# A three-stage fp32 block on one core: the rounded part of W1 by ScalarE for batches 1 to 7, its remainder as a VectorE stage of its own, and new instruction orders

### Which function is being tuned?

```python
def ffn(x):                                        # Bx=4, Sx=1024, D=128, H=512, all fp32
    lt = x[:, 1:17, :]                             # 16 tokens of the batch itself
    even, odd = lt[:, ::2, :], lt[:, 1::2, :]
    m1 = (even[:, :4, :, None] * odd[:, :4, None, :]).reshape(Bx, H, D)
    m2 = (even[:, 4:, :, None] * odd[:, 4:, None, :]).reshape(Bx, D, H)
    h = gelu(einsum('bsd,hd->bsh', x, W1) + scale * einsum('bsd,bhd->bsh', x, m1) + b1)   # exact gelu
    return einsum('bsh,oh->bso', h, W2) + scale * einsum('bsh,boh->bso', h, m2) + b2

x = x + 0.5 * ffn(layernorm(x))
x = x + linear_attention(layernorm(x))             # 16 heads of 8, exp feature map, kv summed over all tokens
x = x + 0.5 * ffn(layernorm(x))
```

### What was edited?

Stage w1 no longer rounds and subtracts for batches 1 to 7: it ends with its four L522 instructions. The rounding to w1h becomes a stage w1h of ACT, and the subtraction a stage w1l of DVE. Batch 0 keeps its four interleaved triples on DVE. The waits are the same ones, split over the engines: ACT waits for the four w1r and for the old place of w1h to be free, DVE waits for w1h. All of ORDER except SP's list is written anew; warm_up.0.1 now follows warm_up.0.0 at the start.

```diff
     "act": (
-        "load.0 norm.0 turn.0 norm.1 up.0.0 up.0.1 turn.1 up.0.2 up.0.3 norm.2 up.1.0 up.1.1 up.1.2 up.1.3 turn.2 "
+        "norm.0 turn.0 norm.1 load.0 turn.1 up.0.0 up.0.1 norm.2 up.0.2 up.0.3 turn.2 up.1.0 up.1.1 up.1.2 up.1.3 "
...
+                if stage == "w1h":
+                    act.wait_ge(s_w1r, LORA * (i + 1))
+                    wait(act, s_u, HB * PER_B * (i - 1))
+                    act.activation(w1h[:, i % 2], flat(w1r[:]), ACT.Copy).then_inc(s_w1h, LORA)
...
-                        dve.wait_ge(s_w1r, LORA * i + mine[-1] + 1)
-                        wait(dve, s_u, HB * PER_B * (i - 1))
-                        dve.tensor_copy(w1h[:, i % 2, part], flat(w1r[:])[:, part]).then_inc(s_w1h, LORA // blocks)
-                        dve.wait_ge(s_w1h, LORA * i + mine[-1] + 1)
-                        dve.tensor_tensor(w1l[:, i % 2, part], flat(w1r[:])[:, part],
-                                          w1h[:, i % 2, part].bitcast(F32), ALU.subtract).then_inc(s_w1, LORA // blocks)
+                        if i == 0:
+                            dve.wait_ge(s_w1r, mine[-1] + 1)
+                            dve.tensor_copy(w1h[:, 0, part], flat(w1r[:])[:, part]).then_inc(s_w1h, 1)
+                            dve.wait_ge(s_w1h, mine[-1] + 1)
+                            dve.tensor_tensor(w1l[:, 0, part], flat(w1r[:])[:, part],
+                                              w1h[:, 0, part].bitcast(F32), ALU.subtract).then_inc(s_w1, 1)
+                if stage == "w1l":
+                    dve.wait_ge(s_w1h, LORA * (i + 1))
+                    dve.tensor_tensor(w1l[:, i % 2], flat(w1r[:]), w1h[:, i % 2].bitcast(F32), ALU.subtract).then_inc(s_w1, LORA)
```

### Where does the old version spend its time?

One profiled execution on the slowest core, in us unless ns is written; L12 is line 12 of the kernel. 1 busy time (PEld: TensorE's weight loads), 2 busy tenths in 40 slices (PEclk: granted clock), 3 DMA queues, 4 the chain that ended last, 5 costly groups with the idle time before them and its releaser, 6 DMA issues. The chain is left out here.

```text
span 177.8 us, 3436 instructions
## 1 busy us (share of the span) xinstructions
PE 167.9 (94%) x1123; PEld 149.9 (84%) x1123; DVE 134.9 (76%) x451; ACT 120.0 (67%) x234; POOL 68.4 (38%) x84
## 2 busy tenths in 40 slices
PE   6699999999999999989998999999999995999993
PEld 6486997899899899878887898889898994989993
DVE  0679998977798938799998999998798695192111
ACT  3458896768869879679875488975776627474510
POOL 4222952707592179412226444022292394000000
PEclk9969999999999999999999999999999999999999
DMA  4990303003000000000000003030003001813204
GB/s 85 329 265 3 101 24 118 0 6 115 5 2 0 6 0 4 0 0 0 0 2 0 4 4 118 6 118 2 0 6 118 0 4 53 243 34 84 59 7 116
DMA packets 17025, 9.06 MB, mean 51 GB/s; under 512 B 1024, under 2 KB 16624, under 8 KB 17008
## 3 DMA queue, kind: packets, MB, share of 16 engines
q1 hardware_dynamic: 16432, 8.52, 17.0%
q10 hardware_dynamic: 576, 0.33, 0.6%
HBM read 6.69 MB, written 2.15 MB: 50 GB/s over the span
## 5 line engine op out<-in xcount | busy, mean ns | idle before, releaser
L681 PEld LDWEIGHTS quad<-w2e,gl 128*128 128x128 f32 x496 | 59.1, 192 | 1.9
L681 PE MATMUL quad<-w2e,gl 128*128 128x128 f32 x496 | 59.5, 275 | 0.0
L408 ACT ACTIVATE gl<-quad,cols 128x512 f32<-128x512 f32 x64 | 43.3, 687 | 20.9 <-PE quad L667 16.5
L384 ACT ACTIVATE xn<-X,nmr,rstd 128x128 f32<-128x128 f32 x64 | 26.1, 484 | 7.8 <-DVE nmr L475 7.8
L665 PE MATMUL quad<-xh,w1h 128*128 128x512 f32 x64 | 28.5, 446 | 2.7 <-ACT gl L408 2.1
L326 POOL TENSOR_TENSOR rstd<-veps,mhalf 128x4 f32<-128x4 f32 x16 | 16.1, 1014 | 26.9 <-DVE veps L121 26.9
L667 PE MATMUL quad<-xh,w1l 128*128 128x512 f32 x64 | 25.3, 395 | 0.0
L666 PE MATMUL quad<-xl,w1h 128*128 128x512 f32 x64 | 25.3, 395 | 0.0
L346 POOL TENSOR_TENSOR X<-X,b2h 128x512 f32<-128x512 f32 x16 | 20.4, 1297 | 1.1 <-DVE b2h L484 1.1
L357 POOL TENSOR_TENSOR qn<-qk,zr 128x512 f32<-128x512 f32 x8 | 8.7, 1083 | 29.4 <-DVE zr L587 24.8
L557 DVE TENSOR_TENSOR X<-quad,X 128x512 f32<-128x512 f32 (+1 forms) x16 | 10.7, 668 | 11.1 <-PE quad L681 11.1
(11 more groups left out here) (94 smaller groups left out, 279.5 us busy)
## 6 DMA issues: line engine op xcount, KB each, us to landing
ev<-token_rows SPq DMA_DIRECT2D x7, 512.0 KB, 3.7
X<-in_x_dram SPq DMA_DIRECT2D x7, 256.0 KB, 5.7
out_dram<-X SPq DMA_DIRECT2D x7, 256.0 KB, 3.5
w1t<-in_w1t_dram SPq DMA_DIRECT2D x1, 256.0 KB, 4.7
w2n<-in_w2t_dram ACTq DMA_DIRECT2D x1, 256.0 KB, 4.9
wa<-in_wa_dram SPq DMA_DIRECT2D x1, 256.0 KB, 6.0
out_dram<-X SPq DMA_DIRECT2D x2, 128.0 KB, 2.1
X<-in_x_dram SPq DMA_DIRECT2D x1, 128.0 KB, 3.5
```

The costliest lines, as they stand in the source:

```text
L384: act.activation(xn[:, i % XN, n], X[:, xslot(i), n], ACT.Identity, bias=nmr[:, i, n:n + 1], scale=rstd[:, i, n:n + 1]).then_inc(s_xn, 1)
L408: act.activation(gl[:, f % 2, j], ps_h[j % 2], ACT.Gelu, bias=cols[:, j:j + 1]).then_inc(s_gelu, 1)
L681: ins = pe.matmul(y[:, n * P:(n + 1) * P], gl[:, f % 2, j, n * P:(n + 1) * P], w2e[:, f // PER_B % 2, j], start=(j == 0), stop=(j == HB - 1))
```

### How fast was the old version?

| what | us |
|---|---|
| median of 3 runs (lowest, highest) | 182.41 (180.42, 182.43) |
| the profiled execution | 179.85 |
| its span, first to last instruction | 177.8 |
| PE busy | 167.9 |
| DVE busy | 134.9 |
| ACT busy | 120.0 |
| POOL busy | 68.4 |

### What happened to the run time?

Run time went down by 2.9%.

| | us |
|---|---|
| before, median of 4 runs (lowest, highest) | 181.41 (180.21, 182.43) |
| after, median of 4 runs (lowest, highest) | 176.12 (175.93, 176.57) |
| ratio, 95% interval | 0.971 [0.963, 0.980] |
| profiled execution: before, after | 179.85, 175.93 |
| its span: before, after | 177.8, 174.2 |

The kernel became faster by 2.9%.

The account below looks back on a forecast made before the run. PE bounds the kernel, busy 167.9 of 177.8 us, with DVE also full in the attention. Start +0.3, attention -0.9, second layer -2.1 sum to -2.7, put on the median 182.41: 179.7 us, range 176.9 to 183.0.

Parts of the forecast that it names:

- The start: Start up to up.1 and turn.2: up.1.0 at 17.4 to 17.95, same work 0.2 to 0.8 us later, taken as +0.3.
- the clock: Rival: idle time between select and turn.1 drops PE to 1.2 GHz for up.0, 1.4 us more, 181.1; chance 0.07.
- The attention: Attention up to up.8.2: four unread multiplications and the wait for mo go, gelu.8.0 ends at 116.9; -0.9 us.
- DVE bounds this stretch, and not all arrives: Step for the attention: of 1.4 us saved on PE only part arrives, because DVE bounds there.
- what DVE saves matters only where PE waits for DVE: Opening claim for the whole kernel: time saved on DVE counts only at PE's waits for DVE; no size of its own.
- The second layer: Near 146 to 150: norm.14 comes ahead of w1.6, biases no longer hold w2.6, PE's gelu wait goes; -2.1 us.
- Putting the saving on the median: Final step: -2.7 us taken from the runs' median 182.41, 2.56 above the profiled execution's 179.85, giving 179.7.
- ACT becomes the bound: Rival: w1h delays gelus PE needs at w1h.3, w1h.5, w1h.7, losing 1.8 of 2.7 us; 181.5; chance 0.14.
- The port: Rival: a POOL bias holds DVE's w1l.5, so PE waits 0.4 to 0.6 us; 180.2; chance 0.08.
- w1h.7: Rival: w1h.7 waits for a late w1.7 and delays chunk 13's gelus on ACT, 4.7 us, 184.4; chance 0.10.
- What the crossing could cost: Handing w1r to ACT and w1h back to DVE: 0 to +2 us, 0.3 at each of seven.
- The lower bound of the unknown terms: Best case of the start, attention, second layer and crossing bounds with all on one side, stated as -4.4 us.

Follow-up runs that it names:

- the code alone: The changed code (cast on ACT, subtraction w1l right behind w1 on DVE) in the kernel before's stage orders: 183.68 us, ratio 1.015 to before.
- the order alone: The changed kernel's orders with the cast put back on DVE ahead of w1l, no w1h on ACT: 178.51 us, ratio 0.986 to before.

### Why was the prediction wrong, point by point?

**The profiled pair.** The span fell by 3.6 us and the time by 3.9, where the sum was -2.7. At up.8.2 the start and the attention had won 1.50 us, foretold net 0.6; from there to the end another 2.1, foretold 2.1; the time outside the span fell from 2.05 to 1.73, 0.3 that no row foretold. This part goes with the cast: 1.7 to 1.8 us lie outside the span in every run of after and of the five other kernels with the cast on ACT, the code alone among them, and 2.0 to 2.1 in every run of before and of the six others with the cast on DVE, the order alone among them. Why, no row shows.

**The start: right.** up.1.0 was put at 17.4 to 17.95 and stands at 17.35; PE has done the same work at 21.99 instead of 21.86, +0.1 against +0.3. The clock stayed at 2.4 GHz, worth some 0.4 to 0.6 us by the version without the four multiplications, inside the stated spread. The rival "the clock" didn't come about.

**The attention: right mechanism, the term mis-sized.** It gave about -1.6, against -0.9. The step that failed is "DVE bounds this stretch, and not all arrives". Of the multiplications alone all of it arrived, 1.1 us. feat.7.1 was put at 113.7, the table load at 114.9 and the end of gelu.8.0 at 116.9; feat.7.1 ended at 113.1, the load came at 114.09, and so the gelu ended near 116.1. DVE's row ran ahead of the walk. What it owes to the missing casts the order alone shows: put back at every batch, they make PE 1.8 us later by up.8.0. The sentence that what DVE saves matters only where PE waits for DVE went by PE's waits in before; in the new order, with DVE's row longer, PE comes later by steps that before's list of waits doesn't show. Which of them the walk placed too late stays open.

**The second layer: right.** The wait is gone by what the text named, POOL's biases and the place of norm.14; each suffices alone. The mark "w2.6 takes 1.5" came out at 1.48, and behind 20 us PE has no wait over 0.5. w1.7 began at 148.48, foretold 149.2.

**Putting the saving on the median: wrong, and the largest miss.** The prediction took the 2.56 us between the profiled execution and the median as something that stays, and added it to the new time. It was the distance of the upper level, and that hangs on the very wait that the change removes: 18 runs of before's order with norm.14 early or the biases late have no upper level, and in the two upper executions that were traced the clock falls behind the wait. The four runs of after lie together: their median is 0.19 above the profiled execution. Of the 3.6 us between forecast and result, 2.4 are this (2.56 - 0.19) and 1.2 the sum (3.9 - 2.7). The step could have been doubted from what there was: the three runs, 180.42, 182.41 and 182.43, already were two levels, and the drop to 0.50 behind 1.70 us of idle time at the start stood beside a wait of 1.9 at 147. The price of the wait was 2.1 us at full clock and about 4 in the executions with the drop.

**The rivals.** "ACT becomes the bound" did not come: ACT took 0.63 for a w1h, and PE's waits for gelu are 0.5 in all. "The port" is real and was missed by 0.13 us at w1l.5. "w1h.7" had its cover, as foretold, and a larger one than foretold. What the crossing could cost was bounded at 2 us; the code in an order that leaves no room for it cost some 1.5 to 2.5.

**Two sums.** The lower bound of the unknown terms adds up to -4.2 (+0.2 - 0.6 - 1.4 - 2.4), not to -4.4. And the price of "the clock", 1.4 us, is that of two quarters of up.0, not four: in before the second one alone lasts from 13.87 to 14.59, and at half the clock each would lose as much again. Neither bears on the result.

### What carries over to other kernels?

Look at the single runs and their mean clock before a saving is put on a median: two levels with nothing between are two things that the program does, and a wait of some 2 us of PE may be what sets the upper one, so that its price can be the wait and a slower clock behind it. Work that goes to another engine pays only in an order that leaves other work at each crossing; the same edit cost some 1.5 to 2.5 us in one order and gave 2.4 in another. Savings can't be expected to add where they end the same wait, and one that is nothing in the old order may be whole in the new one.

### What did the hardware show that was not expected?

The half clock in mid-kernel: 3.4 us at 0.50 behind a wait of 1.9 us in two traced executions, not in a third, with steps of 0.63 instead of 0.39 us. And the hold between VectorE and GpSimd takes small instructions too, and works both ways. DVE's shift of 128x4 takes 0.16 us alone and 1.01 where a bias of POOL has just begun (timelines of DVE and POOL of the changed kernel with norm.14 late):

```profile
145.56 0.16 DVE L483 SCALAR_TENSOR_TENSOR nmr<-mv,rstd 128x4 f32<-128x4 f32 x1
...
156.52 1.01 DVE L483 SCALAR_TENSOR_TENSOR nmr<-mv,rstd 128x4 f32<-128x4 f32 x1
...
156.25 2.52 POOL L350 TENSOR_TENSOR X<-X,b2h 128x512 f32<-128x512 f32 x2
```

and POOL's statistic takes 1.39 us instead of 1.01 where a w1l of DVE (151.61 to 152.30) begins ahead of it (timeline of POOL in after):

```profile
136.29 1.01 POOL L326 TENSOR_TENSOR rstd<-veps,mhalf 128x4 f32<-128x4 f32 x1 [4.00 <-DVE veps L121]
151.78 1.39 POOL L326 TENSOR_TENSOR rstd<-veps,mhalf 128x4 f32<-128x4 f32 x1 [14.48 <-DVE veps L121]
```
